# A loop's uniform start: its reconstruction and inverse made once, used in the first turn of eight images

## What was changed

The reconstruction and its refined inverse are made for turn 0 only and kept in a new buffer `inv`. In the first turns of all eight images (turns 0 to 3 and 100 to 103) GpSimd multiplies x by `inv`; TensorE, ScalarE and VectorE skip the reconstruction except in turn 0; the update reads the constant `start` in place of h. The fills of h go, except for image 0. Counts of semaphores follow the new number of reconstructions.

```diff
 def recon(m, b, k):                                   # tensor
-    u = m * PAIRS + k
-    wait(pe, nu_ready, u - 1)
-    if isinstance(m, int) and m % HALF < IMG:
-        filled(pe, m, b, k)
+    if isinstance(m, int) and m == 0:
+        pe.wait_ge(h_first, 1)
+        pe.wait_ge(h_upper, 1)
+        pe.wait_ge(zeros_set, 5)
+    elif first(m):
+        return
     else:
         pe.wait_ge(doubled[b][k], 8 * (m - b))
+    u = real(m) * PAIRS + k
...
 def recon(m, b, k):                                   # gpsimd
+    to = nu[:, (b * PAIRS + k) % NUB, :, :, 0:IA]
+    of = x[:, b, pair(k)].rearrange("p g (j i) -> p g j i", i=IA)
+    if first(m):
+        if k == 0:
+            pool.wait_ge(x_loaded[b], LOADS * (m // HALF + 1))
+        pool.wait_ge(nu_ready, k + 1)
+        wait(pool, update_full, m * PAIRS + k + 1 - NUB)
+        P.tensor_tensor(to, of, inv[:, pair(k)].rearrange(...), ALU.mult).then_inc(first_ready, 1)
+        return
...
-        def renew(m, b, k):
-                pool.wait_ge(norm_ready, m * PAIRS + k + 1)
-                pool.wait_ge(nu0_ready, (m + 3) * PAIRS + k + 1)
-                if k == PAIRS - 1:
-                    pool.wait_ge(gs_step, 4 * (m + 2) + 2)
-                fill_h(P, b, pair(k), True).then_inc(h_upper, 1)
-                pool.wait_ge(h_upper, n)
...
 def recon(m, b, k):                                   # vector
+    if first(m) and m > 0:
+        return
...
+    if first(m):
+        V.scalar_tensor_tensor(out=inv[:, pair(k)], in0=p, scalar=2.0, in1=y[:, i], op0=ALU.subtract,
+                               op1=ALU.mult, reverse0=True).then_inc(nu_ready, 1)
+        return
...
 def update(m, b, k):                                  # vector
+    was = item
+    if first(m):
+        was = start.rearrange("p (j w) -> p j w", j=1).broadcast_to([128, JA, ROW])
-    V.tensor_tensor(item, item, pu[:, i, 0:NA]...
+    V.tensor_tensor(item, was, pu[:, i, 0:NA]...
...
 def normalise(m, b, k):                               # vector, last iteration
     V.tensor_tensor(windows(to[:, pair(k)]), own, windows(r), ALU.mult).then_inc(norm_ready, 1)
-    if m + IMG < TURNS:
-        dve.wait_ge(norm_ready, PAIRS * m + k + 1)
-        fill_h(V, b, pair(k), False).then_inc(h_lower, 1)
```

More of the change, by code:

```diff
@@ L924, in nnmf @@
     pr, pu, pz = M["pr"], M["pu"], M["pz"]
-    start = Wt["start"]
+    start = Wt["start"][:]
     y = sb("y", [128, 2, 2, NB])
+    inv = sb("inv", [128, G, NB])
     hs = sb("hs", [128, G, NA])
@@ L937, in nnmf @@
     late_stored = {TURNS - i: sem(f"late_stored{i}") for i in (3, 2, 1)}
-    zeros_set, h_upper, h_lower, h_first = sem("zeros_set"), sem("h_upper"), sem("h_lower"), sem("h_first")
+    zeros_set, h_upper, h_first, first_ready = sem("zeros_set"), sem("h_upper"), sem("h_first"), sem("first_ready")
     doubled = [[sem(f"doubled{b}_{k}") for k in range(PAIRS)] for b in range(IMG)]
@@ L962, in fill_h, with first, real, nu_made @@
         return engine.tensor_copy(item, value)
[L964 to L968, removed]
-        else:
-            engine.wait_ge(h_lower, refills(m, b, k) - 1)
-        engine.wait_ge(h_upper, refills(m, b, k))
+    half_now = [0]
+    def first(m):
+        return isinstance(m, int) and m % HALF < IMG
+    def real(m):
+        if not isinstance(m, int):
+            return m - (IMG - 1) - IMG * half_now[0]
+        return m - min(max(m - 1, 0), IMG - 1) - min(max(m - HALF, 0), IMG)
+    def nu_made(engine, m, b, k):
+        if first(m):
+            engine.wait_ge(first_ready, (m // HALF * IMG + b) * PAIRS + k + 1)
+        else:
+            engine.wait_ge(nu_ready, real(m) * PAIRS + k + 1)
     def pair(k):
@@ L978, in final @@
         return isinstance(m, int) and m // IMG % ITERS == ITERS - 1
-    def refills(m, b, k):
-        n = m // HALF * IMG + b
-        return b + 1 if n < IMG else IMG + (n - IMG) * PAIRS + k + 1
     def turn(f, m, b, d, *k):
@@ L998, in slots @@
         for half in range(B // IMG):
-            first = half * ITERS
-            with eng.Fori(first + 1, first + ITERS - 1) as it:
+            at = half * ITERS
+            half_now[0] = half
+            with eng.Fori(at + 1, at + ITERS - 1) as it:
                 iteration(it)
-            iteration(first + ITERS - 1)
+            iteration(at + ITERS - 1)
             if half < B // IMG - 1:
-                iteration(first + ITERS)
+                iteration(at + ITERS)
     LOADS = 16 * NPOS
@@ L1017, in reload @@
             if final(m) and m + IMG < TURNS:
-                sp.wait_ge(nu0_ready, PAIRS * m + PAIRS)
+                sp.wait_ge(nu0_ready, PAIRS * (real(m + 1) - 1))
                 load(b, m // HALF * IMG + b + IMG)
@@ L1032, in double @@
                 if m + IMG < TURNS:
-                    sp.wait_ge(h_lower, refills(m + IMG, b, k) - 1)
+                    sp.wait_ge(norm_ready, m * PAIRS + k + 1)
                     sp.sem_inc(doubled[b][k], 32)
@@ L1047, in step @@
                 if isinstance(m, int) and m == TURNS - 3:
-                    sp.wait_ge(nu0_ready, PAIRS * (TURNS - 2))
+                    sp.wait_ge(nu0_ready, PAIRS * (real(TURNS - 2) - 1))
                     load_first(sp, "x3")
-                    sp.wait_ge(nu0_ready, PAIRS * (TURNS - 1))
+                    sp.wait_ge(nu0_ready, PAIRS * (real(TURNS - 1) - 1))
                     load_first(sp, "ha")
@@ L1087, in recon @@
         def recon(m, b, k):
-            u = m * PAIRS + k
-            wait(pe, nu_ready, u - 1)
-            if isinstance(m, int) and m % HALF < IMG:
-                filled(pe, m, b, k)
+            if isinstance(m, int) and m == 0:
[4 more added lines that the diff above has]
+                return
             else:
                 pe.wait_ge(doubled[b][k], 8 * (m - b))
+            u = real(m) * PAIRS + k
+            wait(pe, nu_ready, u if isinstance(m, int) and m == IMG and k == 0 else u - 1)
             def moving(i, d):
@@ L1149, in fan @@
         def fan(m, b, k):
-            act.wait_ge(nu_ready, m * PAIRS + k + 1)
+            nu_made(act, m, b, k)
             v = nu[:, (b * PAIRS + k) % NUB]
@@ L1181, in recon @@
         def recon(m, b, k):
[L1182 to L1187, removed]
+            to = nu[:, (b * PAIRS + k) % NUB, :, :, 0:IA]
[5 more added lines that the diff above has]
+                wait(pool, update_full, m * PAIRS + k + 1 - NUB)
+                P.tensor_tensor(to, of, inv[:, pair(k)].rearrange("p g (j i) -> p g j i", i=IA), ALU.mult)\
+                    .then_inc(first_ready, 1)
+                return
+            pool.wait_ge(y_ready, real(m) * PAIRS + k + 1)
+            P.tensor_tensor(to, of, y[:, (b * PAIRS + k) % 2].rearrange("p g (j i) -> p g j i", i=IA), ALU.mult)\
                 .then_inc(nu0_ready, 1)
@@ L1206, in total @@
                 P.tensor_tensor(to, to, rows(b, slice(4 + i, 5 + i)), ALU.add).then_inc(gs_step, 1)
-        def renew(m, b, k):
-            if final(m) and m + IMG < TURNS:
-                n = refills(m + IMG, b, k)
-                pool.wait_ge(norm_ready, m * PAIRS + k + 1)
-                pool.wait_ge(nu0_ready, (m + 3) * PAIRS + k + 1)
-                if k == PAIRS - 1:
-                    pool.wait_ge(gs_step, 4 * (m + 2) + 2)
-                fill_h(P, b, pair(k), True).then_inc(h_upper, 1)
-                pool.wait_ge(h_upper, n)
         def step(m, b, k):
@@ L1227, in step @@
                 total(m, b, False)
[L1228 to L1236, removed]
+        fill_h(P, 0, slice(0, G), True).then_inc(h_upper, 1)
+        pool.wait_ge(h_upper, 1)
         for k in range(PAIRS):
@@ L1253, in recon @@
             dve.wait_ge(t_ready, u + 1)
-            dve.wait_ge(nu0_ready, u + 1)
-            V.scalar_tensor_tensor(out=v, in0=p.rearrange("p g (j i) -> p g j i", i=IA), scalar=2.0, in1=v, op0=ALU.subtract, op1=ALU.mult,
-                                   reverse0=True).then_inc(nu_ready, 1)
+            if first(m):
+                V.scalar_tensor_tensor(out=inv[:, pair(k)], in0=p, scalar=2.0, in1=y[:, i], op0=ALU.subtract,
+                                       op1=ALU.mult, reverse0=True).then_inc(nu_ready, 1)
+                return
+            dve.wait_ge(nu0_ready, u + 1 - PAIRS)
+            V.scalar_tensor_tensor(out=v, in0=p.rearrange("p g (j i) -> p g j i", i=IA), scalar=2.0, in1=v,
+                                   op0=ALU.subtract, op1=ALU.mult, reverse0=True).then_inc(nu_ready, 1)
         def update(m, b, k):
@@ L1262, in update @@
                 item = rows(b, pair(k))[:, i]
-                V.tensor_tensor(item, item, pu[:, i, 0:NA].rearrange("p (j w) -> p j w", w=ROW),
+                was = item
+                if first(m):
+                    was = start.rearrange("p (j w) -> p j w", j=1).broadcast_to([128, JA, ROW])
+                V.tensor_tensor(item, was, pu[:, i, 0:NA].rearrange("p (j w) -> p j w", w=ROW),
                                 ALU.mult).then_inc(update_used, 1)
@@ L1282, in normalise @@
```

(7 more changed lines are left out.)

## The computation

```python
def nnmf_conv(x, w):
    wp = jnp.abs(w)
    wp = wp / jnp.maximum(wp.sum(axis=(1, 2, 3), keepdims=True), EPS)
    wt = transpose_kernel(wp, HEADS)              # 6 groups, 3x3
    x = x / jnp.maximum(x.sum(axis=1, keepdims=True), EPS)
    h = jnp.full((n, cout, H, W), 1.0 / cout, x.dtype)
    def step(h, _):
        recon = conv2d(h, wt, HEADS)
        nu = x / jnp.maximum(recon, EPS)
        h = h * conv2d(nu, wp, HEADS)
        h = h / jnp.maximum(h.sum(axis=1, keepdims=True), EPS)
        return (h, None)
    h, _ = lax.scan(step, h, None, length=ITERS)  # ITERS = 25
    return h
```

## The kernel as it stood

| what | value |
|---|---|
| median of the timed runs | 4967.68 us |
| profiled execution: own time, span | 4972.57 us, 4970.8 us |
| busy PE, ACT, DVE, POOL | 4766.6, 4007.0, 3499.0, 2658.7 us |
| share of PE in the chain that ended last | 72% |
| product x times inverse, L1185, POOL | x600, 1930 ns each |
| last x of the first image landed, first half | 1063.3 us |
| pieces of VectorE's fill L962 in the chain, first half | 5.43 us at 1086.94, 5.82 us at 1109.90 |
| one image's store from hs, first issue to landing (one case) | 2844.56 to 2853.95 us |
| granted PE clock, 2000 to 2174 us; 2841 to 2866 us | 1.00; 0.86 |

### Profiler output for the unedited kernel

How to read it: one execution, slowest core, us unless ns; L and a number is a source line. 1 busy time by engine, 2 the same in 40 slices (tenths; PEclk the granted TensorE clock), 3 DMA queues, 4 the chain that set the end, 5 groups by cost and what they waited for, 6 DMA issues and landing times.

```text
span 4970.8 us, 71638 instructions
## 1 busy us (share of the span) xinstructions
PE 4766.6 (96%) x23730; PEld 2245.2 (45%) x23730; DVE 3499.0 (70%) x4721; ACT 4007.0 (81%) x5029; POOL 2658.7 (53%) x1844
## 2 busy tenths in 40 slices
PE   5999999879999999999999899999999999999999
PEld 3444444424444444444444344444444444444444
DVE  6777777657777777777777677777777777777654
ACT  2677767668888888888888778888888888888565
POOL 0444444345665656666565666665566666556332
PEclk8999999989999999999999999999999999999999
DMA  2111111034454455545455645545554544555431
GB/s 53 42 45 39 39 39 30 20 60 70 73 75 73 74 75 75 74 74 75 73 74 75 97 72 75 74 73 75 75 75 73 75 74 73 75 75 93 106 78 57
DMA packets 2194311, 338.63 MB, mean 68 GB/s; under 512 B 2176289, under 2 KB 2188865, under 8 KB 2188865
## 3 DMA queue, kind: packets, MB, share of 16 engines
q1 hardware_dynamic: 2190032, 317.68, 40.0%
q10 hardware_dynamic: 4208, 20.07, 1.5%
HBM read 49.74 MB, written 39.22 MB: 18 GB/s over the span
## 4 chain that ended last, share of the span: by engine, by line
PE 72%; DVE 2%; POOL 2%; ACT 1%; issue 1%; DMA 1%; SPq 0%; POOLq 0%; DVEq 0%
PE pu L1078 16%; PE pu L1083 16%; PE pr L1078 16%; PE pr L1083 16%; PE pz L1116 3%; PE pr L1433 2%; PE pz L1439 1%; PE pu L1439 1%; PE pr L1444 1%; DVE field L1541 1%; POOL quotients L1185 1%; DMA field<-field 0%; POOL field L962 0%; DVE field L962 0%; PE pz L1448 0%
## 5 line engine op out<-in xcount | busy, mean ns | idle before, releaser
L1185 POOL TENSOR_TENSOR quotients<-field,y 128x812 f32<-128x812 f32 x600 | 1158.2, 1930 | 1314.7 <-ACT y L1141 1308.5
L1078 PE MATMUL pu<-quotients,mb 128*64 128x406 f32 x4800 | 963.1, 515 | 17.1 <-DVE field L1263 15.8
L1263 DVE TENSOR_TENSOR field<-field,pu 128x406 f32<-128x406 f32 x1200 | 638.9, 574 | 478.0 <-PE pu L1083 460.8
L1078 PE MATMUL pr<-field,ma 128*64 128x406 f32 x4800 | 946.1, 508 | 22.2 <-DVE quotients L1256 7.7
L1083 PE MATMUL pu<-quotients,mb 128*64 128x406 f32 x4800 | 960.5, 513 | 0.0
L1083 PE MATMUL pr<-field,ma 128*64 128x406 f32 x4800 | 943.8, 507 | 0.0
L1256 DVE SCALAR_TENSOR_TENSOR quotients<-pr,quotients 128x812 f32<-128x812 f32 x600 | 602.6, 1004 | 469.7 <-POOL quotients L1185 468.5
L1137 ACT ACTIVATE y<-pr,cst 128x812 f32<-128x812 f32 x600 | 559.1, 932 | 317.3 <-PE pr L1083 317.3
L1251 DVE SCALAR_TENSOR_TENSOR pr<-pr,y 128x812 f32<-128x812 f32 x600 | 602.6, 1004 | 8.4 <-ACT y L1141 8.4
L1078 PEld LDWEIGHTS pu<-quotients,mb 128*64 128x64 f32 x4800 | 392.9, 135 | 463.9 <-issue 432.2
L1078 PEld LDWEIGHTS pr<-field,ma 128*64 128x64 f32 x4800 | 387.1, 135 | 472.3 <-issue 423.4
(11 more groups left out here) (182 smaller groups left out, 5129.4 us busy)
## 6 DMA issues: line engine op xcount, KB each, us to landing
field<-field SPq DMA_DIRECT2D x1152, 210.2 KB, 4.9
xb_scratch<-xp SPq DMA_DIRECT2D x8, 1218.0 KB, 10.2
field<-xb_scratch SPq DMA_DIRECT2D x64, 152.2 KB, 7.1
field<-ha_scratch SPq DMA_DIRECT2D x8, 1218.0 KB, 12.3
xin<-in_x ACTq DMA_DIRECT2D x8, 1176.0 KB, 7.7
x<-in_x SPq DMA_DIRECT2D x8, 1176.0 KB, 9.1
x_scratch<-x SPq DMA_DIRECT2D x8, 1176.0 KB, 5.6
field<-x_scratch SPq DMA_DIRECT2D x8, 1176.0 KB, 8.2
```

Source lines behind the costliest of these rows:

```text
L1078: nc.tensor.matmul(banks[half, i], middle(i)[:, half], moving(i, 0), start=True, stop=True, skip_group_check=True)
L1185: P.tensor_tensor(nu[:, (b * PAIRS + k) % NUB, :, :, 0:IA], x[:, b, pair(k)].rearrange("p g (j i) -> p g j i", i=IA), y[:, (b * PAIRS + k) ...
L1263: V.tensor_tensor(item, item, pu[:, i, 0:NA].rearrange("p (j w) -> p j w", w=ROW), ALU.mult).then_inc(update_used, 1)
```

## Forecast, written ahead of the run

It took TensorE to bound steady turns, GpSimd the first half's first turns, and the store with a falling clock three second-half steps. Savings of 30 and 28 us, together about 60, gave 4908 us, 8 times in 10 between 4893 and 4926.

## On the chip

Change in run time: -1.1%.

The kernel after takes 4913.28 us (median of four runs, 4909.35 to 4916.33) against 4966.25 us before (median of four runs, 4959.86 to 4971.79). The ratio is 0.9891, 95% interval 0.9878 to 0.9903: 54 us less, between 48 and 61.

A forecast was written before the change was run, and what follows sets the result against it.

The forecast's parts named there:

- The steady turn is TensorE's, 17.4 us, and stays.: Steady loop: TensorE is the limit, working without a gap, 17.37 us from one channel sum to the next.
- About 58 us of TensorE's time will not be what counts: Seven first turns: TensorE alone would give back 58 us, but GpSimd's 10.7 us a turn sets a floor of about 11.
- First half, 30 us.: Turns 0 to 2: 19 us from shorter turns plus 11 us from two whole-image fills gone, 30 us saved.
- Second half: three turns from 24.6 to 18 us, set by the store, 20 us.: Adding-up of turn 98 to 101: fills go, store and falling clock stay; 18 us a step expected, 20 us saved.
- The step after them from 19 to 11 us, 8 us.: Second half, step after the three store-bound ones: falls from about 19 to 11 us, saving 8 us.
- The way to no gain: First turns: crowded row copies, x loads and stores make TensorE wait, its clock halves, all given back, 4966 us.
- 30 and 28 us: Savings by half: 30 us in the first; 28 us in the second, from 20 us and 8 us.
- the 19 us of shorter turns in the first half: First half, turns 0 to 2: each goes from 17.4 to about 11 us, 19 us in all.
- the fills' term: First half: two whole-image fills standing in the chain, 5.4 and 5.8 us, go, saving 11 us.

## Looking back

### Why the prediction came near in the sum and missed in two of its terms

The main cause of the gain: the change takes away two things, the reconstruction in seven of the eight first turns and nearly all fills of h, and at the start of the second half either of them alone is nearly enough. There GpSimd's product, VectorE's Newton step, VectorE's normalisation and GpSimd's fill had formed a ring of 6.48 us a pair; in three turns of 73.85 us GpSimd stood idle for 20.1 us in waits for that normalisation. With the fills gone and every reconstruction kept, the stretch from TensorE's channel sum of turn 96 to that of turn 103 fell from 155.4 to 130.4 us; with the reconstruction gone and the fills kept, to 134.4 us; with both gone, to 131.0 us. Either cut brings the turns down to the next limit, the single buffer `hs` from which images are stored: VectorE's three waits for the store came to 7.4 us before, 9.5 us with the fills gone, 14.1 us with the reconstruction gone and 17.8 us with both gone. No run gave the kernel before a second store buffer, so how much of its 73.85 us was the store's stays open. In the first half the two add up for the most part: from the first load of x to the sum of turn 2 they gave 13.1 and 16.7 us alone, 25.1 us together. By the timed runs the parts alone gave 31 (23 to 39) and 40 us (32 to 49), both 54 us (48 to 61).

- *The steady turn is TensorE's, 17.4 us, and stays.* Right.
- *About 58 us of TensorE's time will not be what counts, since another engine sets the first turns.* Right that TensorE alone doesn't set them; wrong in which engine. The step that failed is that GpSimd's work of 10.7 us, with its waits, sets a first turn at about 11 us. A first turn took 12.85 us, and GpSimd stood idle for 2.26 us of it. What sets it is the single buffer `pu`, which TensorE writes the update into and VectorE must read before TensorE may go on: 3.05 us of TensorE, 1.08 us of VectorE and 0.16 us of handing over, 4.28 us a pair with rounding, three times a turn. In the steady turn the reconstruction had stood in that gap and hidden it. When TensorE was let into each bank of `pu` by itself, the turn fell to 11.37 us with GpSimd's work untouched. The Trainium skill, page "Perfetto Trace Analysis", section "Optimization Strategy", says that a gap which repeats on an engine that should be saturated can mean too few buffers for the next tile; the trace agrees, with 1.25 us of idle TensorE ahead of a pair.
- *First half, 30 us.* 25.1 us. The fills were worth 13.1 us there by themselves, against the 11 us that I had read as pieces of VectorE's fill; the missing reconstruction brought 12.0 us on top of them, against 19, as first turns took 12.85 us and not 11.
- *Second half: three turns from 24.6 to 18 us, set by the store, 20 us.* Right, and by the mechanism named, a wait for the store: from the sum of turn 98 to that of turn 101 73.83 us fell to 55.18, 18.4 us a turn and 18.7 us saved. With a second store buffer the same stretch took 38.5 us. What I didn't see is that the missing reconstruction has no part in this while there is one store buffer: with every reconstruction kept the turns are as short. With two it would have one (argued, no run shows it), since the 12.84 us a turn measured there are less than the 17.4 us that TensorE needs with its reconstructions.
- *The step after them from 19 to 11 us, 8 us.* Failed: 19.34 us fell to 17.38, 2.0 us saved. That stretch holds the reconstruction of two pairs of the next turn as well; the like stretch of the first half, without a store, took 15.4 us. Besides, the row copies are issued behind the last image's store, and TensorE waited for them, as the chain of the kernel after shows:

```profile
2838.09 0.92 SPq L1046
...
2839.05 5.80 DMA field<-field
...
2844.89 1.59 PE pr L1085 x8
```

- *The way to no gain, DMA so close together that all is given back.* It didn't come: TensorE's wait for row copies there was 1.7 us. A longer one, 5.2 us between the sums of turns 96 and 97, was 6.2 us in the kernel before. There a row copy stands in SyncE's order behind the loads of x; with it that turn takes 25.3 us (26.4 before, 24.2 to 26.3 in the other runs), which the change leaves nearly as it was.

The terms of the prediction, 30 and 28 us, add up to 58 us, which it carried on as about 60; 53 us came between the medians. The 20 us of the store held; the 8 us of the step behind it and the 19 us of shorter turns in the first half were too large. Against that the fills' term was 2 us too small, and 3.7 us between the sums of turns 96 and 98 came from no term. So the sum came out nearer than its terms, partly by luck.

### What to carry to other kernels

Work on the busiest engine can hide the handing over of a single buffer beside it: before work is taken out, add up the ring (write, wait, read, wait) that is left, not only each engine's own load. Where several costs meet in one ring, taking out any of them may give the same time, so parts tested alone don't add up; test them alone and together. Behind such a ring look for the next limit, here a single store buffer that was worth another 13 us (4900.0 us with two).

### What the runs showed of the hardware

A wait of a few microseconds cost TensorE its clock. In the kernel after, eight matmuls into `pu` took 2.98 us behind a gap of 3.72 us at 2807.05, and 1.63 us behind a gap of 1.25 us at 2812.86. From 2807 to 2810 us the granted clock was 0.50, the lower of its two levels 1.2 and 2.4 GHz, and from 2812 to 2817 us 1.00, the higher. The rows by stage (stretch, length, busy time of PE, PEld, DVE, ACT and POOL, granted clock, DMA share, GB/s) show 1.00 at the start of the store-bound turns and a mean of 0.80 in the last of them:

```profile
2776.00:2789.00 13.00, 6.13 (x34) 2.42 (x30) 5.82 (x10) 7.56 (x10) 10.83 (x8) 1.00 0.68 138
...
2824.00:2841.00 17.00, 13.25 (x58) 5.25 (x60) 8.46 (x14) 5.54 (x8) 10.48 (x8) 0.80 0.40 80
```

GpSimd's product took 4.24 us instead of 1.92 beside a fill of VectorE. The timeline of the kernel before:

```profile
1085.51 4.29 POOL L962 COPY field<-start 64x4872 f32<-64x4872 f32 x1
...
1086.85 5.50 DVE L962 COPY field<-start 64x4872 f32<-64x4872 f32 x1
1089.88 4.24 POOL L1185 TENSOR_TENSOR quotients<-field,y 128x812 f32<-128x812 f32 x1
```

VectorE's fill ended at 1092.35 and the product at 1094.12 us, 1.77 us later, so nearly all of the product ran behind the fill. The Trainium skill, page "SBUF — State Buffer", section "SBUF: two separate sides", says that GpSimd and a VectorE instruction in a two-port mode share a pair of ports under an exclusive lock, which the one that starts first holds for its whole instruction. The trace agrees with it here, since the product's extra 2.3 us are about its 2.47 us of overlap with the fill. It was so the other way round: in all three whole-image fills by VectorE of the first half that began beside one of GpSimd, VectorE's ended 2.54 or 2.55 us behind GpSimd's (1089.80 and 1092.35 us here), whether it had taken 4.26, 5.50 or 5.89 us in all.
